# Local attention on eight cores: one order of steps across tiles, and masks as products after the exponential

## The diff under test

The steps of all tiles stand in one list: A follows S by three steps (four for the first group of a pair) also across a tile's end, and there are four exponential buffers instead of two. O of a tile comes six steps and more after the next tile's first step. The next tile's projections have an order of their own. The masks are no longer added in PSUM: after the exponential, DVE multiplies the masked 128-column blocks by a table of zeros and ones (event K), and A waits for that. ACT takes the logarithms of the denominators from PSUM itself, DVE copies only the numerators, and M is one product of 128 partitions instead of two of 64. The cosine products and the scaling of the tables go from POOL to DVE. The ring of V has 10 blocks, not 12, and the parts of the feed-forward's hidden size are put in another order of sizes (4, 4, 3, 3, 4, 4 blocks). The tables of zeros and ones are loaded in the layer norm's stage.

```diff
-PARTS = [CH[0:4], CH[4:8], CH[8:12], CH[12:16], CH[16:19], CH[19:22]]
+PARTS = [CH[0:4], CH[4:8], CH[8:11], CH[11:14], CH[14:18], CH[18:22]]
-LLAG = 2
+LLAG = 3
+    def beside(p):
+
+        k0, k1, q0, q1 = ("k", 0), ("k", 1), ("q", 0), ("q", 1)
+        v0, v1 = values(p)
+        return [("R", p) + k0, ("N", p) + k0, ("R", p) + k1, ("T", p) + k0, ("N", p) + k1,
+                ("R", p) + q0, ("T", p) + k1, ("N", p) + q0, ("R", p) + q1, ("T", p) + q0,
+                v0, ("N", p) + q1, v1, ("T", p) + q1]
...
-    for t in range(NLQ + 1):
-        gs = (2, 3, 4) if (l == 1 and t == 0) else (1, 2, 3, 0, 4)
-        ss = [(t, hp, g) for hp in range(4) for g in gs] if t < NLQ else []
-        outs = [("O", t - 1, j) for j in range(4)] if t > 0 else []
-        aux = proj(t + 1) if t + 1 < NLQ else []
-        done = 0
-        late = []
-        for i in range(len(ss) + LLAG):
-            if i >= LLAG:
-                s_ = ss[i - LLAG]
-                ev.append(("A",) + s_)
-                ev += late
-                late = []
-                if s_[2] == gs[-1]:
-                    ev.append(("D",) + s_[:2])
-                    late = [("M",) + s_[:2]]
-            if i < len(ss):
-                ev.append(("S",) + ss[i])
-            if i < len(outs):
-                ev.append(outs[i])
-            upto = (i + 1) * len(aux) // (len(ss) + LLAG)
-            ev += aux[done:upto]
-            done = upto
-        ev += late
-        if not ss:
-            ev += [o for o in outs if o not in ev]
+        ev += first(p)
+    groups = [(2, 3, 4) if (l == 1 and t == 0) else (1, 2, 3, 0, 4) for t in range(NLQ)]
+    units = [(t, hp, g) for t in range(NLQ) for hp in range(4) for g in groups[t]]
+    begin = [units.index((t, 0, groups[t][0])) for t in range(NLQ)] + [len(units)]
+    at_a, at_s, at_o, at_aux, at_m, at_k = {}, {}, {}, {}, {}, {}
+    for n, (t, hp, g) in enumerate(units):
+        at_s[n] = [("S", t, hp, g)]
+        step = n + LLAG + (1 if g == groups[t][0] else 0)
+        if group_masks(t, g):
+            at_k.setdefault(n + 1, []).append(("K", t, hp, g))
+        at_a.setdefault(step, []).append(("A", t, hp, g))
+        if g == groups[t][-1]:
+            at_a[step].append(("D", t, hp))
+            at_m.setdefault(step + 1, []).append(("M", t, hp))
+    for t in range(NLQ):
+        for j in range(4):
+            at_o.setdefault(begin[t + 1] + LLAG + 3 + j, []).append(("O", t, j))
+        if t + 1 < NLQ:
+            items = beside(t + 1)
+            for m, e in enumerate(items):
+                at_aux.setdefault(begin[t] + 1 + m * (begin[t + 1] - begin[t]) // 13, []).append(e)
+    for i in range(len(units) + LLAG + 8):
+        for part in (at_k, at_a, at_s, at_o, at_aux, at_m):
+            ev += part.get(i, [])
     return ev
 
 
...
+
-    out = []
-    for (s, lo, hi, at) in group_blocks(t, g):
-        if s <= 2:
-            out.append((at + e + 128 * s - lo, 0, 128, "L"))
-        if s >= 4:
-            out.append((at + e + 128 * (s - 4) - lo, 0, 128, "U"))
-        if s == 3 and e:
-            out.append((at, 126, 2, "U"))
-    return out
+    if g == 0:
+        return [(e, 256 + e, 2, 0, 128, "L")]
+    if g == 1:
+        return [(e + 256, 0, 1, 0, 128, "L")]
+    if g == 2:
+        return [(0, 0, 1, 126, 2, "U")] if e else []
+    if g == 3:
+        return [(0, 0, 1, 0, 128, "U")]
+    return [(0, 256, 2, 0, 128, "U")]
...
-    NEX = 2
+    NEX = 4
+    NVB = 10
...
-                seen = -NH - 1
-                    if ev[0] == "R":
-                        p, kq, j = ev[1:]
-                        r0, w = kcols(p) if kq == "k" else tile(p)
-                        d0 = r0 - tile(p)[0]
-                        if p != seen:
-                            seen = p
-                            wt = tile(p)[1]
-                            g.wait_ge(tab_ld, 16 * (p + NH + 1))
-                            g.tensor_scalar_mul(out=tab[:, 0, 0:wt], in0=tab[:, 0, 0:wt],
-                                                scalar1=B.pcol(l, PV_KS)).then_inc(tab_q, 1)
-                            g.tensor_scalar_mul(out=tab[:, 2, 0:wt], in0=tab[:, 2, 0:wt],
-                                                scalar1=B.pcol(l, PV_QS)).then_inc(tab_q, 1)
-                            g.wait_ge(tab_q, 2 * (p + NH + 1))
-                        g.wait_ge(rawd, k + 1)
-                        if k > 0:
-                            g.wait_ge(t3d, k)
-                        ct = tab[:, 0:1, d0:d0 + w] if kq == "k" else tab[:, 2:3, 0:w]
-                        g.tensor_mul(out=t1[:, :, 0:w], in0=raw[k % 2][:, :, 0:w],
-                                     in1=ct.to_broadcast([128, 2, w])).then_inc(t1d, 1)
-                    elif ev[0] == "O":
+                    if ev[0] == "O":
...
                     elif ev[0] == "S":
                         t, hp, g = ev[1:]
                         pe.wait_ge(outd, NUM[("T", t, "q", hp // 2)] + 1)
-                        msk = bool(group_masks(t, g))
-                        for n, (s, lo, hi, at) in enumerate(group_blocks(t, g)):
+                        bl = group_blocks(t, g)
+                        for n, (s, lo, hi, at) in enumerate(bl):
                             kc = ((3 * t - 4 + s) % 12) * 128
                             for side in (0, 1):
                                 hf = slice(64 * side, 64 * side + 64)
                                 mm = pe.matmul(B.bank(s2 + side)[:, at:at + hi - lo],
                                                Kr[hf, hp, kc:kc + 128], Qr[hf, hp, lo:hi],
-                                               start=(n == 0), stop=not msk,
-                                               tile_position=(64 * side, 0))
-                        for n, (at, m0, wm, which) in enumerate(group_masks(t, g)):
-                            mk = (B.mU if which == "U" else B.mL)[:, m0:m0 + wm]
-                            for side in (0, 1):
-                                mm = pe.matmul(B.bank(s2 + side)[:, at:at + wm], B.ident, mk,
-                                               start=False, stop=(n == len(group_masks(t, g)) - 1))
+                                               start=True, stop=True, tile_position=(64 * side, 0))
                         mm.then_inc(u_done, 1)
                     elif ev[0] == "A":
                         t, hp, g = ev[1:]
-                        pe.wait_ge(exd, k + 1)
+                        if ("K", t, hp, g) in NUM:
+                            pe.wait_ge(mskd, NUM[("K", t, hp, g)] + 1)
+                        else:
+                            pe.wait_ge(exd, k + 1)
                         gs = (2, 3, 4) if (l == 1 and t == 0) else (1, 2, 3, 0, 4)
                         if g == gs[0]:
                             pe.wait_ge(vd, LASTOF[("V", t)])
                             if t + hp > 0:
                                 pe.wait_ge(avc, 4 * t + hp)
+                                pe.wait_ge(dln, 4 * t + hp)
                         bl = group_blocks(t, g)
                         for side in (0, 1):
                             for n, (s, lo, hi, at) in enumerate(bl):
                                 m = 3 * t - 4 + s
                                 mm = pe.matmul(B.bank(6 + side)[:, lo:hi],
-                                               Vr[:, m % 12, hp, 64 * side:64 * side + 128],
+                                               Vr[:, m % NVB, hp, 64 * side:64 * side + 128],
                                                ex[k % NEX][:, side, at:at + hi - lo],
                                                start=(g == gs[0]),
                                                stop=(g == gs[-1] and n == len(bl) - 1))
...
                     elif ev[0] == "D":
                         t, hp = ev[1:]
                         w = LQ[t][1]
-                        a.wait_ge(avc, k + 1)
+                        a.wait_ge(avd, NUM[("A", t, hp, 4)] + 1)
                         if k > 0:
                             a.wait_ge(abd, k)
-                        a.activation(out=rd[0:64, 0:w], in_=avs[64:128, 0, 0:w], func=AF.Ln)
-                        a.activation(out=rd[64:128, 0:w], in_=avs[0:64, 1, 0:w],
-                                     func=AF.Ln).then_inc(dln, 1)
+                        a.activation(out=rd[0:64, 0:w], in_=B.bank(6)[64:128, 0:w], func=AF.Ln,
+                                     bias=B.eps18[64:128, :])
+                        a.activation(out=rd[64:128, 0:w], in_=B.bank(7)[0:64, 0:w],
+                                     func=AF.Ln, bias=B.eps18[0:64, :]).then_inc(dln, 1)
                         a.wait_ge(dln, k + 1)
                         a.activation(out=rd[:, 0:w], in_=rd[:, 0:w], func=AF.Exp,
                                      scale=-1.0).then_inc(den, 1)
 
...
             def _(v):
+                seen = -NH - 1
                 for ev in EV:
                     k = NUM[ev]
                     if ev[0] == "R":
                         p, kq, j = ev[1:]
```

(107 more changed lines are left out.)

## The computation

```python
def local_attention(q, k, v):                 # 8 heads of 64, windows of 512 queries
    bq = q.reshape(b, h, w, WINDOW, d) * QK_SCALE
    bk, bv = (look_around(bk), look_around(bv))   # the window before, and its own
    sim = jnp.einsum('bhwid,bhwjd->bhwij', bq, bk)
    mask = (i < j) | (i > j + WINDOW) | (j == -1)
    sim = jnp.where(mask, -jnp.finfo(sim.dtype).max, sim)
    attn = jax.nn.softmax(sim, axis=-1)
    return jnp.einsum('bhwij,bhwjd->bhwid', attn, bv)
...
def _layer(x, ...):
    q, k, v = jnp.split(shift_token(x) @ wqkv, 3, axis=-1)
    q, k = rotary_xpos(l2norm(q) * qs, l2norm(k) * ksc)
    x = x + local_attention(q, k, v) @ wo
    h = layernorm(shift_token(x)) @ w1 + b1
    a, g = jnp.split(h, 2, axis=-1)
    return x + (a * gelu(g)) @ w2 + b2
```

## Baseline

| what | us |
|---|---|
| median of three runs | 3830.49 |
| profiled execution, its own time | 3829.83 |
| its span, slowest core (all cores 3809.2 to 3828.2) | 3828.2 |
| PE busy | 3108.9 |
| DVE busy | 1697.0 |
| ACT busy | 1555.8 |
| POOL busy | 347.4 |

### Its profile

One profiled execution on the slowest core, in us unless ns is written; L12 is line 12 of the kernel. 1 busy time (PEld: TensorE's weight loads), 2 busy tenths in 40 slices (PEclk: granted clock), 3 DMA queues, 4 the chain that ended last, 5 costly groups with the idle time before them and its releaser, 6 DMA issues. The chain is left out here.

```text
span 3828.2 us, 46958 instructions; the slowest of 8 cores (3809.2 to 3828.2 us)
## 1 busy us (share of the span) xinstructions
PE 3108.9 (81%) x15962; PEld 1292.8 (34%) x15962; DVE 1697.0 (44%) x2398; ACT 1555.8 (41%) x1767; POOL 347.4 (9%) x429
## 2 busy tenths in 40 slices
PE   5979889889999895347777499999877766999993
PEld 2434223222222221023333144444333322444430
DVE  1112545434333232575554733334655546433449
ACT  0111869678889692224444311111244451111112
POOL 2101000000000000012121101100212120000000
PEclk9989989899999997568887699999888877999995
DMA  7567130212120302530000402222100040221105
GB/s 113 65 69 88 43 66 21 58 22 52 22 51 6 66 4 58 150 100 9 5 9 1 66 1 35 36 37 38 21 9 5 5 64 4 34 34 26 20 17 182
DMA packets 133718, 163.69 MB, mean 43 GB/s; under 512 B 8734, under 2 KB 121760, under 8 KB 133364
## 3 DMA queue, kind: packets, MB, share of 16 engines
q0 software_dynamic: 75952, 80.62, 15.3%
q1 hardware_dynamic: 57540, 80.06, 7.8%
HBM read 205.04 MB, written 39.10 MB: 64 GB/s over the span
## 5 line engine op out<-in xcount | busy, mean ns | idle before, releaser
L630 ACT ACTIVATE A_ex<-psAll 128x1410 bf16<-128x1410 f32 (+5 forms) x760 | 886.1, 1299 | 184.5 <-PE psAll L594 172.0
L575 PE MATMUL psAll<-A_ex,A_V 128*128 128x470 bf16 (+5 forms) x2224 | 552.4, 353 | 13.0 <-DVE A_avs L642 8.0
L1438 ACT ACTIVATE F_gl<-psAll,pvc 128x462 bf16<-128x462 f32 (+2 forms) x220 | 142.0, 645 | 962.4 <-PE psAll L1397 962.4
L594 PE MATMUL psAll<-A_q,A_K 64*128 64x470 bf16 (+5 forms) x2224 | 401.9, 352 | 43.9 <-ACT A_ex L630 23.4
L1512 DVE SCALAR_TENSOR_TENSOR F_h<-psAll,pvc,F_gl 128x462 bf16<-128x462 f32 (+2 forms) x220 | 153.2, 697 | 615.6 <-ACT F_gl L1438 603.9
L1177 ACT ACTIVATE L_ex<-psAll,bias_l 128x768 bf16<-128x768 f32 (+2 forms) x232 | 203.5, 894 | 269.7 <-PE psAll L1122 225.0
L1394 PE MATMUL psAll<-XB,WA 128*128 128x462 bf16 (+1 forms) x880 | 195.6, 366 | 101.4 <-DVE F_h L1512 73.9
L575 PEld LDWEIGHTS psAll<-A_ex,A_V 128*128 128x128 bf16 x2224 | 163.9, 98 | 313.9 <-issue 250.4
L642 DVE TENSOR_SCALAR A_avs<-psAll 128x470 f32<-128x470 f32 x48 | 31.1, 648 | 466.3 <-PE psAll L575 466.1
L1492 DVE TENSOR_TENSOR X<-X,psAll 128x462 f32<-128x462 f32 (+1 forms) x400 | 232.7, 626 | 1.5 <-DVE X L1492 1.3
L1080 PE MATMUL psAll<-XB,WA 128*128 128x384 bf16 (+3 forms) x864 | 181.2, 376 | 54.1 <-PEq L710 24.8
(11 more groups left out here) (147 smaller groups left out, 3570.0 us busy)
## 6 DMA issues: line engine op xcount, KB each, us to landing
A_x<-xk POOLq DMA_DIRECT2D x64, 256.0 KB, 12.0
WA<-w POOLq DMA_DIRECT2D x54, 256.0 KB, 11.0
F_WB<-w POOLq DMA_DIRECT2D x52, 256.0 KB, 14.3
A_xr<-xk SPq DMA_DIRECT2D x48, 235.0 KB, 4.8
rspill<-A_xr SPq DMA_DIRECT2D x48, 235.0 KB, 5.7
A_wo<-woT POOLq DMA_DIRECT2D x24, 384.0 KB, 8.7
L_r<-rspill SPq DMA_DIRECT2D x16, 462.0 KB, 6.7
x0spill<-X SPq DMA_DIRECT2D x4, 1848.0 KB, 12.5
```

Of the source, the lines that this page charges most:

```text
L575: mm = pe.matmul(AV[side][:, lo:QW], B.V4[:, kb, hp, 64 * side:64 * side + 128], ex[n % NEX][:, i, lo:QW], start=(kb == 0), stop=(kb == nk ...
L594: mm = pe.matmul(B.bank(set0 + i)[:, lo:QW], B.K[64 * side:64 * side + 64, hp, kb * 128:(kb + 1) * 128], qh[k % 3][64 * side:64 * side + 6 ...
L630: a.activation(out=ex[n % NEX][:, 0:np_, lo:QW], in_=B.ps[:, 3 * (u % 2):3 * (u % 2) + np_, lo:QW], func=AF.Exp, scale=0.125).then_inc(exp ...
```

## Expected

In local attention PE is busiest but nothing saturates; the order of steps bounds it. 45 + 20 + 40 + 45 - 20 = 130 us off, nearly all on the path, gives 3700 us, between 3640 and 3780.

## Measured

Change in run time: -2.8%.

The changed kernel takes 3725.28 us (median of four runs, 3716.10 to 3726.15) against 3831.11 us of the kernel before in the same runs: a ratio of 0.9721, 95% interval 0.9702 to 0.9741, 106 us less.

What follows compares the result with a forecast made beforehand.

Steps and rivals of the forecast that it cites:

- Waits taken by the order: Local attention, PE's waits: 45 of 68.8 us for copied sums, 20 of 41.4 for exponentials, 40 of 50.2 before output products.
- The division: Local attention, DVE's load: one division product instead of two saves 25 us.
- The mask matmuls, 69.8 us busy, leave PE; I count 45: Local attention, PE: removing the mask matmuls saves 45 us of their 69.8 busy, since matmuls overlap.
- less 20 for new waits: Local attention: DVE then stands near PE in load, so new waits for masks cost perhaps 20 us.
- The price of the products on DVE: Local attention, DVE: 284 mask products of 256 columns at about 0.2 us each, some 57 us.
- Cosine products: Local attention, DVE: 54 products add some 31 us; K and Q products without POOL beside them give back some 50.
- The feed-forward's parts: Feed-forward stages: the reordered parts of the hidden size were taken as nothing.

## Review

### Why the prediction was right

The sum was close (106 us measured, 130 forecast), in part by luck: one of its terms had the wrong sign, new waits weren't in it, and a rise of PE's granted clock that it doesn't mention made up for much of both.

**The main cause.** Two parts carry the gain: the new order of the steps, over tile borders and with a lag of three (70.0 us), and the division with its logarithms read from PSUM (45.4 us). The masks as products on DVE take 28.5 us back. In the sum of both local stages (from the first raw projection to the feed-forward, median over the cores) the steps from one kernel to the next are:

| kernel | us | step |
|---|---|---|
| before | 830.0 | |
| logarithms from PSUM, one division product | 784.6 | -45.4 |
| and cosine products on DVE, four exponential buffers and the rest, but the old order and masks in PSUM | 769.5 | -15.1 |
| and the new order, lag of three steps | 699.5 | -70.0 |
| and masks as DVE products: the changed kernel | 728.0 | +28.5 |

The steps were measured in this sequence; in another, each may be worth something else.

**Where the time went.** In the stretches from the first to the last score matmul of both layers PE was busy 534.8 us before and stood still (ran no matmul) 169.2. With everything changed but the masks, which are still matmuls, it was busy 479.0 and stood still 101.1: 68 us less waiting, and 56 us less busy time for the same matmuls, at a granted clock of 0.92 to 0.93 instead of 0.83 (534.8 scaled by these clocks gives an estimate of 480). In the changed kernel it was busy 462.4 and stood still 144.8.

**Waits taken by the order: right in kind.** The prediction took 105 us off three of PE's waits, 45 until DVE had copied the sums, 20 for exponentials, 40 for a tile's last division, and credited order, lag and buffers with all of it. In the changed kernel the wait of the products with V for the copy is 14.0 us (68.8 before), that of the output products for the last division 5.6 (50.2), and that for exponentials as such next to nothing (41.4), with 16.8 for masked ones in its place. So these three fell by more than forecast, but new waits took the place of most of it: over the stretches PE stands still only 24 us less than before. Order and division together are worth 115 us of time, near those 105, but part of this is busy time at a higher clock and not waits.

**The division, whose own gain for PE the prediction didn't name.** It counted only 25 us of DVE's time saved by one product instead of two. With only this part changed (logarithms read from PSUM, numerators alone copied, one product) the kernel before took 3786.8 us where it took 3832.3 beside it, 45 us less, and its wait for exponentials fell from 41.4 to 9.4 us. Before, ACT's queue held a logarithm that waited for DVE's copy, and the exponentials behind it waited too; two rows of ACT and one of PE from the kernel before show it:

```profile
1895.72 0.52 ACT L1185 ACTIVATE L_rd<-L_avs 64x384 f32<-64x384 f32 x1 [4.05 <-DVE L_avs L1247]
...
1897.30 1.69 ACT L1177 ACTIVATE L_ex<-psAll,bias_l 128x768 bf16<-128x768 f32 x2
...
1898.34 0.80 PE L1137 MATMUL psAll<-L_ex,L_V 128*128 128x384 bf16 x2 [1.32 <-ACT L_ex L1177]
```

But 29.3 us of PE's waiting for the logarithms came in, so that over the stretches PE stood still only 15.3 us less; 27.2 us are less busy time, at a granted clock of 0.87 to 0.88 instead of 0.83. Why the clock rose there stays open, and so does which of the part's three edits did most.

**The term that failed: "The mask matmuls, 69.8 us busy, leave PE; I count 45", less 20 for new waits.** A gain of 25 was forecast; a loss of 28 was measured. With masks put back as matmuls, and all else as changed, the kernel took 3698.6 us (one run) instead of 3725.3. With no masks at all it took 3707.5, so the matmuls cost nothing that shows and the DVE products about 20 us. The error was to price PE's busy time as time: in the stretches PE stands still 144.8 of 607 us after the change, waiting for DVE and ACT. Against the kernel without masks, the mask matmuls add 35.1 us in which PE runs nothing else; but PE stood still 27.7 us less, and its other matmuls were busy 443.9 us instead of 460.1, at a granted clock of 0.92 to 0.93 instead of 0.89. So two things offset them: waits that they fill, and the clock.

**The price of the products on DVE.** They were put at 0.2 us by a third of a product of 768 columns; they take 0.288 us each, 72.6 us in all instead of 57. The waits for masked exponentials, 16.8 us, are near what was forecast (20), and most of what the products cost shows as standing still: 144.8 us with them, 128.8 with no masks. The other 9 us to the kernel with mask matmuls are the offset of the paragraph above.

**New waits that the prediction lacked.** PE waits 43.7 us for squares. At a tile's start DVE stands until the DMA of the rotation tables lands, scales them, and only then squares the projection; the new list puts the norms' matmul right behind it. With masks in PSUM these waits are 41.7 us, so they don't come from the masks; with the scaling and the cosine products back on POOL they are 15.8, and with both on DVE, masks in PSUM and the old order 8.7. So the long waits take the new order and the work on DVE together. How much time a second table buffer would save wasn't tried.

**Cosine products: held neutral, in fact a small gain.** Alone they bring about 7 us; put back on POOL in the changed kernel they cost about 6. The K product does halve as forecast, from 2.01 to 0.89 us, but PE's wait for the copy of the sums fell only by some 8 us with it, from 68.8 to 60.9.

The feed-forward's parts were taken as nothing, and that holds: the first of these stages takes 610.4 us before and 610.2 after.

### What to carry to other kernels

Before taking work off the busiest engine, look whether that engine stands still beside the work: if it waits for the engine that is to take the work over, the move can lengthen the wait and save nothing. An engine that goes through its list in order should hold no instruction that waits on a slower neighbour's queue when a source it can read itself is there: the part in which ACT takes the logarithms from PSUM brought 45 us. And a change of several parts is to be split: here the best version had one of its parts left out.

### What the runs showed of the hardware

The same matmuls took 27 us less busy time when only the division was changed (534.8 to 507.6 us over both stretches), with the granted clock, a mean over its levels of 1.2 and 2.4 GHz, going from 0.83 to about 0.875; it reached 0.92 to 0.93 where PE stood still least, 101.1 of 580.1 us. The busy time goes with the clock: 534.8 scaled by 0.83 to 0.875 gives an estimate of 507. The Trainium skill says on its page "TensorE: Matmul & The Clock Gate", section "What's actually happening", that activity is what releases the throttle; the run with the least standing still agrees. But the share of standing still alone doesn't order these runs: it is 24% both before the change (169.2 of 704.0 us) and after (144.8 of 607.1), at 0.83 and at 0.88 to 0.89.

DVE's K product, mostly of 768 columns with a bf16 result, took 2.02 us with POOL's products beside it and 0.89 us without. The Trainium skill's page "Trainium Architecture — The Big Picture", section "What this means for kernel authors", has DVE and GpSimd contend for one pair of SBUF ports by an exclusive lock; the direction agrees, and the size here is a factor of 2.3.

On DVE the mask product of 256 columns took 288 ns and the square of 768 columns 541 ns: a third of the columns took over half of the time, so here the small products cost more than their share.
